# Graph layer of a four-layer graph network: the copies, transposes and output rows placed elsewhere in four engines' queues

**Profile.** The page is one execution under the profiler, slowest core; times in us unless marked ns, Lnnn a source line. Parts: engine busy times, 40 slices in busy tenths (PEclk is TensorE's granted clock), DMA queues, the critical chain, the costliest instruction groups (busy, mean ns, idle before and its releaser), DMA issues.

```text
span 395.1 us, 11341 instructions; the slowest of 8 cores (391.7 to 395.1 us)
## 1 busy us (share of the span) xinstructions
PE 342.8 (87%) x4028; PEld 308.4 (78%) x4028; DVE 273.3 (69%) x1312; ACT 253.8 (64%) x941; POOL 142.8 (36%) x211
## 2 busy tenths in 40 slices
PE   6999999999999999999999868788887778885552
PEld 5999999999999999999999756666666666764441
DVE  3467888667788867666757742667777786786664
ACT  1477777777776777677757731557566664766641
POOL 1244655455566544233344340213123132232121
PEclk9999999999999999999999996888989898889555
DMA  7900000130000005000000000000000000000001
GB/s 179 270 21 2 2 2 3 24 100 0 2 2 2 2 16 151 2 2 3 2 2 2 2 2 0 2 2 2 2 2 28 2 30 2 27 19 12 30 27 53
DMA packets 11959, 10.17 MB, mean 26 GB/s; under 512 B 2944, under 2 KB 11904, under 8 KB 11904
## 3 DMA queue, kind: packets, MB, share of 16 engines
q1 hardware_dynamic: 11904, 9.46, 8.4%
HBM read 7.36 MB, written 2.10 MB: 24 GB/s over the span
## 4 chain that ended last, share of the span: by engine, by line
PE 77%; DVE 12%; ACT 6%; issue 3%; DMA 1%; DVEq 0%; SPq 0%; ACTq 0%
PE psum L439 46%; PE psum L471 8%; PE psum L538 6%; PE psum L694 6%; PE psum L515 6%; DVE probs_all L1258 4%; ACT probs_all L978 3%; DVE probs_all L1247 2%; PE psum L735 2%; DMA raw_w<-in_attn_w 1%; DVE probs_t_all L1266 1%; DVE bn L1127 1%; ACT qt L943 1%; PE psum L725 1%; PE psum L555 1%
## 5 line engine op out<-in xcount | busy, mean ns | idle before, releaser
L978 ACT ACTIVATE probs_all<-probs_all,neg_max 128x128 f32<-128x128 f32 x128 | 49.7, 391 | 42.4 <-DVE neg_max L1247 42.4
L864 ACT ACTIVATE probs_all<-probs_all,neg_max 128x128 f32<-128x128 f32 x192 | 74.1, 390 | 1.6 <-DVE neg_max L1087 1.6
L323 POOL TENSOR_TENSOR probs_all<-probs_all,rcp 128x512 f32<-128x512 f32 x24 | 25.0, 1040 | 92.1 <-DVE rcp L1097 92.1
L344 POOL TENSOR_SCALAR x_rows<-y_sum,neg_mean,rstd 128x256 f32<-128x256 f32 x62 | 38.9, 635 | 27.1 <-ACT rstd L890 26.6
L1087 DVE CUSTOM_DVE_ANT_0 probs_all<-psum,attn_mask 128x128 f32<-128x128 f32 x192 | 42.3, 286 | 0.0
L1247 DVE CUSTOM_DVE_ANT_0 probs_all<-psum,graph_mask 128x128 f32<-128x128 f32 x128 | 29.4, 287 | 16.4 <-PE psum L694 16.4
L864 ACT ACTIVATION_READ_ACCUMULATOR probs_all<-probs_all,neg_max 128x1 f32 x192 | 36.3, 189 | 0.0
L1258 DVE SCALAR_TENSOR_TENSOR probs_all<-psum,probs_all 128x128 f32<-128x128 f32 x128 | 31.0, 286 | 6.7 <-ACT probs_all L978 6.1
L881 ACT ACTIVATE ot_hi<-psum 128x512 fp32r<-128x512 f32 x24 | 14.3, 596 | 32.2 <-PE psum L538 32.2
L471 PE MATMUL psum<-ident,probs_all 64*128 64x64 f32 x640 | 29.0, 233 | 4.6 <-DVE probs_all L1258 2.7
L332 POOL TENSOR_TENSOR x_keep<-x_rows,bias_rows 128x512 f32<-128x512 f32 x24 | 31.3, 1303 | 4.7 <-DMA bias_rows<-in_attn_bo 3.2
(11 more groups left out here) (120 smaller groups left out, 1015.6 us busy)
## 6 DMA issues: line engine op xcount, KB each, us to landing
x_rows<-in_x SPq DMA_DIRECT2D x8, 256.0 KB, 5.5
raw_w<-in_attn_w SPq DMA_DIRECT2D x2, 1024.0 KB, 9.0
out<-x_rows SPq DMA_DIRECT2D x8, 256.0 KB, 2.1
raw_w<-in_gcn_w SPq DMA_DIRECT2D x1, 1024.0 KB, 7.6
raw_w<-in_attn_w SPq DMA_DIRECT2D x2, 256.0 KB, 5.8
raw_w<-in_attn_w SPq DMA_DIRECT2D x1, 512.0 KB, 6.9
bias_rows<-in_attn_bo SPq DMA_DIRECT2D x3, 128.0 KB, 3.9
mask_words<-in_adj SPq DMA_DIRECT2D x8, 32.0 KB, 5.6
```

Of the source, the lines that this page charges most:

```text
L323: pool.tensor_tensor(probs[s][:, 0], probs[s][:, 0], rcp[s][:, 0:H].unsqueeze(2).to_broadcast([P, H, N]), ALU.mult).then_inc(probs_ready[0 ...
L344: last = pool.tensor_scalar(x_rows[:, it % NT, s, b], y_sum[s][:, b * D:(b + 1) * D], neg_mean[s][:, b:b + 1], rstd[s][:, b:b + 1], ALU.ad ...
L864: last = act.activation(probs[s][:, b, h, :], probs[s][:, b, h, :], ACT.Exp, scale=-1.0, bias=neg_max[s][:, b * H + h:b * H + h + 1], accu ...
L978: last = act.activation(job_probs[half][:, b, r], job_probs[half][:, b, r], ACT.Exp, scale=-1.0, bias=neg_max[half][:, b * 4 + r:b * 4 + r ...
```

**Timings so far.**

- three runs: 412.63, 397.36, 396.97 us; median 397.36
- profiled execution: 396.85 us; span of its slowest core 395.1 us
- busy over the span: PE 87%, DVE 69%, ACT 64%, POOL 36%
- chain that ended last: PE 77%, DVE 12%, ACT 6%
- granted TensorE clock, eight cores: 0.920 to 0.928
- one step of the graph layer, 299.20 to 316.60 us: PE busy 13.84 of 17.40 us, DVE 13.37, ACT 11.24, POOL 5.04
- its granted clock, first and second half: 1.00 and 0.81

**Computes.**

```python
x = _layernorm(x + _L0_gnn_ref(x, adj, ...))      # L1 and L2 alike: attention with an adjacency mask
...
# L3: the graph layer
m = embs @ map_w.T + map_b
sem = heads(m);  n = sem / maximum(norm(sem), COS_EPS)
cos = einsum('bhsd,bhtd->bhst', n, n) * (~sm);  cos_adj = (cos > 0.1)
q = heads(m @ q_w.T + q_b);  k = heads(m @ k_w.T + k_b)
p_attn = softmax(where(sm, NEG, q @ k.T / sqrt(dk))) * keep
adj = cos_adj * p_attn
Ax = einsum('hbst,hbtd->hbsd', adj, heads(embs @ gcn_map_w.T + gcn_map_b))
out = relu(Ax @ gcn_W.T / (adj.sum(-1) + 1.0))
x = _layernorm(x + out)
```

**Modification.** The order of the calls in the loop over the steps changes on three engines; no operation is added, left out or resized. TensorE: the transposes of the output of `old` and of the normalised rows of `new` now stand in the first half, ahead of the transposes of x, and those of the gates of half 0 right behind the second half's scores. ScalarE: the copy of the output stands behind the inverse norms, and the copy of n ahead of all exponentials of half 1. VectorE: both map/value additions of a unit stand at the start of the step, the output rows right behind their scales, and the copy of the gates of half 0 behind the first two maxima of half 1.

```diff
 # TensorE
                 if new < UNITS:
                     graph_project_k(new)
+                if old >= 0:
+                    transpose_out(old)
+                if new < UNITS:
+                    transpose_n(new)
                 if ahead < UNITS:
                     graph_transpose_x(ahead)
                 if cur < UNITS:
                     job(cur, 1)
-                if old >= 0:
-                    transpose_out(old)
+                    transpose_gates(cur, 0)
                 if ahead < UNITS:
                     graph_map_value(ahead, 0)
-                if new < UNITS:
-                    transpose_n(new)
-                if ahead < UNITS:
                     graph_map_value(ahead, 1)
-                if cur < UNITS:
-                    transpose_gates(cur, 0)
 # ScalarE
                     gates_high(old, 1)
+                if cur < UNITS:
+                    graph_exps(cur, 0, 1)
                 if new < UNITS:
                     inverse_norms(new)
-                if cur < UNITS:
-                    graph_exps(cur, 0, 1)
+                if 0 <= old < UNITS:
+                    out_copy(old)
                 if new < UNITS:
                     graph_q(new)
...
                 if ahead < UNITS:
                     graph_xt_hi(ahead)
-                if 0 <= old < UNITS:
-                    out_copy(old)
-                if cur < UNITS:
-                    graph_exps(cur, 1, 0)
-                    graph_exps(cur, 1, 1)
                 if new < UNITS:
                     graph_n(new)
                 if cur < UNITS:
-                    graph_exps(cur, 1, 2)
-                    graph_exps(cur, 1, 3)
+                    for r in range(4):
+                        graph_exps(cur, 1, r)
 # VectorE
             graph_xt_lo(1)
-            map_value_rows(1, 0)
...
                 if new < UNITS:
+                    map_value_rows(new, 0)
                     map_value_rows(new, 1)
...
                 if old >= 0:
                     output_scale(old)
+                    output_rows(old)
                 if cur < UNITS:
                     job_gates(cur, 0, 2)
...
                     job_maxima(cur, 1, 0)
                     job_maxima(cur, 1, 1)
-                if old >= 0:
-                    output_rows(old)
-                if cur < UNITS:
+                    gates_low(cur, 0)
                     job_maxima(cur, 1, 2)
                     job_maxima(cur, 1, 3)
-                    job_gates(cur, 1, 0)
-                if ahead < UNITS:
-                    map_value_rows(ahead, 0)
-                if cur < UNITS:
-                    job_gates(cur, 1, 1)
-                    gates_low(cur, 0)
-                    job_gates(cur, 1, 2)
-                    job_gates(cur, 1, 3)
+                    for r in range(4):
+                        job_gates(cur, 1, r)
```

**Outcome.** Faster: a run takes 3.4% less time than it did.

| | before | after |
|---|---|---|
| runs | 412.63, 397.36, 396.97, 397.93 us | 384.00, 383.60, 384.75, 383.67 us |
| median | 397.64 us | 383.84 us |
| profiled execution | 396.85 us | 384.00 us |
| span of its slowest core (core 0 in both) | 395.1 us | 382.2 us |
| granted clock, eight cores | 0.920 to 0.928 | 0.934 to 0.949 |

The ratio is 0.9662, with a 95% interval from 0.9638 to 0.9687: the kernel is 3.4% faster. Ratios, and the times told of the experiments, leave out executions in which the cores of one die ran at a lower clock than the others, and no rows are read from such cores. The change moves calls in the queues of three engines, TensorE, ScalarE and VectorE; the title counts one too many.

What follows compares the result with a forecast made beforehand. The prediction took TensorE's order, not its work, to bound each step's second half. Gaining 3.0 us there and paying 1.1 in the first nets 1.9, six times 11.4: 397.4 - 11.4 + 0.5 = 386.5 us, range 381 to 393.

Steps and rivals of the forecast that it cites:

- main mechanism: Second half of a graph-layer step: bound by TensorE's order, gate transposes of half 0 running last; VectorE idle 1.51 us.
- The second half: 9.04 to about 6.0 us, 3.0 gained a step: Graph-layer step's second half: early gate transposes, and out and n transposes moved out, gain 3.0 us.
- The 7.33 us that it started from: TensorE's need in the second half, 307.57 to 314.90, before taking off 1.04 and about 0.33 us.
- the other path of the prediction: Second half without TensorE's queue: scores of 1.49, eight exponentials of 0.39 and the ends, about 5.5 us.
- The first half: a price of 1.1 us a step: First half: VectorE waits for out transposes and scales output before the last two gates; 0.69 to about 1.73 us.
- perhaps 0.5 us net: Last two steps, nothing projected ahead: early output scaling costs about what the second half gives, 0.5 us lost.
- a way to a loss: Scaling's wait for out transposes reaches 3 us or more, last two steps lose 2 us: about 399 us; slower: 0.05.

**Why the prediction was right, and which of its terms missed.**

The prediction was 386.5 us (381 to 393), faster; measured were 383.84 us against 397.64, ratio 0.966. Its main mechanism holds: the second half of a step was bound by the order of TensorE's queue and not by its work. But the sum left out TensorE's clock; two of its sizes were off, in opposite directions, and a third came out right for a reason that is only in part its own. A step here is the handling of one unit of two graphs, and its halves are the scores of four heads each.

**The main cause, right.** The change is faster because TensorE now transposes the gates of half 0 right behind the second half's scores, ahead of both map/value projections and not behind them. Before, VectorE stood still for 1.51 us ahead of the copy of these gates, with the last gates of half 1 waiting behind it, and TensorE then waited 1.72 us for those. With only these transposes put back behind the projections the changed kernel took as long as the one before (ratio 1.003, interval 0.998 to 1.008). With only VectorE's copy put back it kept its gain (385.47 us). The rest of the change makes room for this: the transposes of gates, n and output pass through the same PSUM banks, and the waits in the code let the gates in only when n has been copied out, and n only when the output rows have been. By itself the rest gained nothing on the slowest core and little elsewhere: at full clock a step took 8.35 + 7.5 us before, and 9.21 + 6.52 us with the gate transposes put back, and the median core's span was then 390.5 us, against 393.2 before and 380.2 with the whole change. The other moved calls were not undone one by one, so how these 3 us divide among them is open.

**The second half: 9.04 to about 6.0 us, 3.0 gained a step.** Measured over six steps: 53.3 us before, 35.5 after, 2.96 a step. That the number agrees is in part luck. The 7.33 us that it started from lay in a half whose mean granted clock was 0.81, and its durations were taken as fixed. At full clock such a half took 7.5 us before and takes 5.67 now, so the order gives 1.8 us; the other 1.1 us a step is clock. Nor is TensorE the bound of the new half, as the sum had it: its chain is the scores, eight exponentials on ScalarE in 3.21 us, and the last gates. That was the other path of the prediction, there put at 5.5 us.

**What the clock adds.** The forecast had no term for it. In core 0's six steps, halves with a low stretch cost 9.7 us over full clock before (8.3 in second halves, 1.4 in a first half) and 1.5 us after. So 8.2 of the 15.6 us gained there are clock, and 7.4 are order: 11.0 in the second halves, less 3.6 in the first. The place of the gate transposes is behind both: with them put back, the wait before the scores was again 1.72 us in place of 0.88, and the clock fell again in four of the six second halves of that core. By the rows of the two kernels the change in this wait and the change in the clock go together; that it fell because of this one wait is inferred; no run varied the wait alone. The Trainium skill describes such a case on its page "TensorE: Matmul & The Clock Gate", in the section "A second HAM failure mode: psum-queue depth-cycling": where TensorE idles briefly but often between groups of products, its clock swings between its two levels. These traces agree: with waits of 1.72, 1.07 and 0.76 us in a step the granted clock of the graph steps was 0.88 to 0.90 over the eight cores, and with waits of about 1.0, 1.0 and 0.9 us it was 0.94 to 0.98.

**The first half: a price of 1.1 us a step.** In the steps in which both kernels ran at full clock and had the output of one unit to write and the layer norm of another to finish, it is 0.86 us (8.35 to 9.21): VectorE waits 0.62 us for the out transposes and scales for 0.69, ahead of the last two gates. Over the six steps it is 0.36 us a step, as the first step has no old unit (7.79 to 7.55), the second costs 0.35, and one first half of before ran partly at the low clock (9.74 to 9.21). This term was too large by 0.7 us a step, 4.4 us in all. It is the term by which the gain was forecast too small; at full clock alone it was too large by 0.24 us a step, and the rest is the low clock of one half before and the two steps that have less to finish.

**The last two units: "perhaps 0.5 us net".** Measured: 2.8 us lost on core 0 (43.8 us before, 46.6 after). The unit before the last gained 0.66 us; the last unit's first half went from 8.02 to 10.67 us, and the end from 19.48 to 20.28. The forecast had said that nothing is left there to hide the early scaling behind, and sized that too low. In the last unit VectorE is ready for the output rows as soon as in a full step, about 6.1 us behind the start of the scores, but the out transposes come later, though nothing is projected: TensorE runs at its low clock, and its gated values take 1.93 us against 1.08. So two moved operations stand in the queues with longer waits: ScalarE's output copy waits 1.4 us ahead of two heads' exponentials, and VectorE's output rows 1.96 us, against 0.62 in a full step, ahead of two heads' gates. At the end, VectorE's statistics of the unit before also stand behind the last output rows, on the chain. Moving VectorE's rows back for these passes gave nothing (383.63 us), as ScalarE's copy still held the exponentials and the gate transposes then waited 1.75 us. With the old order on all three engines for these passes the first half was 8.02 us again, and the kernel took 381.15 us, ratio 0.962 (0.958 to 0.966).

**The sum.** Forecast: 3.0 and 1.1 us a step, net 1.9 a step or 11.4 in all, less 0.5 at the end, 10.9 us gained. Core 0: 2.96 and 0.36 a step, 15.6 in all, less 2.8, 12.8 us gained. The first half's term and the tail's were mis-sized by 4.4 and 2.3 us, and partly cancel. The forecast had named a way to a loss, and one half of it came: the last two units did lose more than 2 us, but a wait of 3 us or more for the out transposes ahead of gates did not occur; the longest is the 1.96 us in the last unit.

**What to carry to other kernels.**

When several engines run fixed queues, look for the product that many wait for and whose own inputs are long ready, and issue it first; what it shares a buffer with must move too, and by itself that move need not gain anything. Read a half's length at each level of TensorE's clock separately before adding up: the order that shortened TensorE's waits gave time twice here, in core 0's six steps 7.4 us by itself and 8.2 us by the clock. A queue order tuned for the steady steps should be looked at again for the last ones, where the waits are others, and then on all engines at once: one engine's queue put back alone gained nothing here.

**What the runs showed of the hardware.**

- In the kernel before, core 0's granted clock fell to its lower level (1.2 of 2.4 GHz) in each of six steps of 17.4 us, in which TensorE's two longest waits were 1.7 and 1.1 us. From 100 to 200 us, in the attention layers, TensorE was busy for all 100 us on all eight cores of the profiled execution, and the granted clock was 1.00. The second half of a step took 7.5 us at full clock and 9.05 with a low stretch.
- Ten filling products a step, in two of its three waits, did not stop this: on core 0 the low stretch moved into the first half, in every other step, for a gain of 0.4% in all. Such a first half was at 0.83 although TensorE was busy for all of its 10.30 us.
- The low stretches do not fall in the same steps on every core: of the changed kernel's six second halves, cores 0 and 3 had two long ones and core 2 one. As the metric is the slowest of eight cores, such stretches also cost by their spread: with the gate transposes put back, the eight cores of one execution spread over 390.6 to 399.4 us, against 379.3 to 382.2 in the profiled one of the changed kernel.
